# Statistics of two early tiles on ScalarE, an earlier first quantisation, and small weight scales in PSUM

### Which function is being tuned?

```python
xn = layernorm(x)                                  # (x - mean) / sqrt(var + 1e-5)
h = layernorm(xn) * gamma + beta
keys = h @ Wk.T + bk
values = h @ Wv.T + bv
a = exp((keys @ Wka.T + bka) / sqrt(256))
a = a / cumsum(a, axis=tokens)
attn = cumsum(a * keys, axis=tokens) * values
# feed branch: xn and Wf are quantised in blocks of 32 to a 6-bit grid
scale = max(abs(block)) / 7.5
q = nearest_on_grid(block / scale) * scale         # for xn and for Wf
out = x + attn + (q(xn) @ q(Wf).T + bf)
```

### What was edited?

The statistics of tiles 2 and 3 move from VectorE (`tile_stats`) to ScalarE, as a sum, a mean, a sum of squares about the mean, and a variance. VectorE only copies them into place. The second group of inverse roots becomes tiles 1 and 2, the third tile 3 alone. ScalarE normalises tile 2 instead of VectorE. On GpSimd, tile 0 is quantised ahead of the feed weight and ahead of the normalisation of tile 1. The score weights are scaled first, and the scales of the other three (`other_rows`) come after the roots of tiles 1 and 2. The folded bias and the spreading of the feed weight's maximum come after the first scores. Tile 1 is loaded ahead of the bias rows. Four small arrays of the weight scales lie in PSUM. The orders of steps 0, 1 and 2 are written anew on all engines, and steps from 3 on keep theirs.

```diff
+        row_max = small(320, 4, H)
+        row_pow = small(328, 4, H)
+        f_max = small(336, H, D // BLK)
+        f_scale = small(352, H, D // BLK)
...
-            if k in (FIRST, -1):
-                return k + 2, k + 3
-            if k == 0:
-                return 2, 4
+            if k <= 0:
+                return {FIRST: (0, 1), -1: (1, 3), 0: (3, 4)}[k]
...
                 if k == FIRST:          # TensorE
                     fold_weights()
-                    spread_top()
-                    fold_bias()
                 if k == -1:
                     turn_z(0)
                     turn_z(1)
                     turn_weights(ATT, G[1])
+                if k == 0:
+
+                    score(0)
+                    fold_bias()
+                    score(1)
+                    spread_top()
+                    turn_z(0)
+                    turn_z(1)
                     turn_weights(KEY, F[1])
-                if k == 0:
-
-                    score(0)
                     pe.wait_ge(s_coef, 1)
                     turn_weights(VAL, G[3])
-                    score(1)
-                    turn_z(0)
                     key(0)
-                    pe.wait_ge(s_wlo[KEY], 1)
                     turn_weights(FFN, F[1])
-                    turn_z(1)
                     key(1)
...
+                def early_sums(t):      # ScalarE
+
+                    act.wait_ge(x_in[t % UNROLL], 16 * (t // UNROLL) + 16)
+                    for j in range(J):
+                        ins = act.activation(unused[:, 0, j], xs[:, t, j], ACT.Identity, accum_out=x_sum[:, t, j:j + 1])
+                    ins.then_inc(early_stat, 1)
+
+                def early_means(t, made):
+
+                    act.wait_ge(early_stat, made)
+                    act.activation(early[:, t, :, 0], x_sum[:, t], ACT.Copy, scale=1.0 / D).then_inc(early_stat, 1)
+
+                def early_squares(t, made):
+
+                    act.wait_ge(early_stat, made)
+                    for j in range(J):
+                        ins = act.activation(unused[:, 1, j], xs[:, t, j], ACT.Square, scale=-1.0, bias=early[:, t, j, 0:1],
+                                             accum_out=x_sq[:, t, j:j + 1])
+                    ins.then_inc(early_stat, 1)
...
                     high(ATT, G[1])
+                    early_sums(2)
+                    early_means(2, 1)
+                    early_squares(2, 2)
+                    early_variances(2, 3)
                     guess()
                 if k == 0:
+                    weight(0)
+                    weight(1)
+                    d_high()
+                    early_sums(3)
+                    z_high_turned(0)
+                    z_high_turned(1)
                     high(KEY, F[1])
+                    log_sum(0)
+                    high(VAL, G[3])
+                    log_sum(1)
                     sum_beta(VAL, 4)
+                    share(0)
+                    take_keys(0)
+                    early_means(3, 5)
+                    high(FFN, F[1])
+                    share(1)
+                    normalise(0)
+                    normalise(1)
+                    normalise(2)
+                    normalise(3)
+                    take_keys(1)
+                    z_high()
+                    early_squares(3, 6)
+                    early_variances(3, 7)
+                    bias_high()
...
                 if k == 0:              # GpSimd
-                    normalise()
                     quantise(0)
                     dequantise(0)
+                    quantise_feed()
+                    normalise()
+                    scale_key_value()
+                    d_low(0)
                     split_bias()
+                    quantise(1)
+                if k == 1:
+                    weigh_keys()
+                    z_low(1)
+                    dequantise(0)
+                    attend()
                     d_low(0)
-                    quantise(1)
-                    dequantise(1)
+                    quantise()
+                    dequantise()
...
                 if k == -1:             # VectorE
+                    att_rows()
+                    block_max(1)
+                    block_scale(0, 1)
+                    z_low(0)
+                    block_scale(1, 1)
+                    z_low(1)
+                    block_scale(2, 1)
                     key_bias()
-                    att_rows()
-                    other_rows()
-                    z_low(0)
-                    z_low(1)
                     low(ATT, G[1])
                     tile_stats(1)
-                    score_key_coefs()
+                    ffn_scales(0)
                     tile_mean_var(1)
+                    ffn_scales(1)
+                    take_early(2)
+                    ffn_scales(2)
                     radicand(0)
                     radicand(1)
                     halve()
+                    score_coefs()
                     for s in range(5):
                         refine(s)
+                    other_rows()
+                    key_coefs()
...
-                    tile_stats(2)
...
-                    tile_stats(3)
...
-                    for s in range(5):
-                        refine(s)
-                    normalise()
-                    block_max()
```

More of the change, by code:

```diff
@@ L148, in build @@
         bn = sb("bn", [P, GROUP, J, 6])
+        x_sum = sb("x_sum", [P, GROUP, J])
+        x_sq = sb("x_sq", [P, GROUP, J])
+        early = sb("early_mean_var", [P, GROUP, J, 2])
+        unused = sb("unused", [P, 2, J, D], F16)
         rad_ln = sb("rad_ln", [P, 2, GROUP, J])
@@ L199, in build @@
         s_coef = sem("coef_ready")
+        s_key_coef = sem("key_coef_ready")
         x_in = [sem(f"x_in{k}") for k in range(UNROLL)]
@@ L204, in build @@
         aggr_done = sem("aggr_done")
+        early_stat = sem("early_stat")
+        early_taken = sem("early_taken")
         rad_step = sem("rad_step")
@@ L312, in _ @@
             rows_in(w_nat[VAL], wv, s_w[VAL])
+            load(1, 1, 1)
             sp.dma_start(bias_f32[:, 0], bf.rearrange("(a d) -> a d", a=1).broadcast_to((P, D))).then_inc(s_bias_in, 16)
@@ L316, in _ @@
                     sp.dma_start(b_col[:, m, :], src.rearrange("(h p) -> p h", p=P)).then_inc(s_cols, 16)
-            for n in range(1, 8):
+            for n in range(2, 8):
                 if n >= UNROLL:
@@ L477, in turn_z @@
                     elif k == 0:
-                        wait(pe, diff_done, 2)
-                    turn_tiles(T if f == 0 else G[2], [z[:, (k + 1) % 2, j, f * P:(f + 1) * P] for j in range(J)], zt_done)
+                        pe.wait_ge(s_up, 1)
+                    turn_tiles((T, G[2] if k < 0 else F[0])[f], [z[:, (k + 1) % 2, j, f * P:(f + 1) * P] for j in range(J)], zt_done)
                 def turn_back(pair):
@@ L614, in z_high_turned @@
                     wait(act, zt_done, 2 * (k + 1) + 1 + f)
-                    copy(z_turned[:, k + 1, 0, :, f], (T if f == 0 else G[2])[:].rearrange("p (j t) -> p j t", j=J), zhi_first)
+                    copy(z_turned[:, k + 1, 0, :, f], (T, G[2] if k < 0 else F[0])[f][:].rearrange("p (j t) -> p j t", j=J), zhi_first)
                 def z_high():
@@ L648, in take_keys @@
                         wait(act, pooled_done, 2 * (n - 2) + 1 + h)
+                        if k == 0 and h == 0:
+                            act.wait_ge(s_key_coef, 1)
                         act.activation(keys[:, k % 2, h], G[2 * h + 1][:], ACT.Identity, bias=key_bias_col[:, h:h + 1],
@@ L661, in log_sum, with early_variances @@
                         act.activation(sums[:, k % 2, h], sums[:, k % 2, h], ACT.Ln).then_inc(lns_done, 1)
+                def early_sums(t):
[12 more added lines that the diff above has]
+                    ins.then_inc(early_stat, 1)
+                def early_variances(t, made):
+                    act.wait_ge(early_stat, made)
+                    act.activation(early[:, t, :, 1], x_sq[:, t], ACT.Copy, scale=1.0 / D).then_inc(early_stat, 1)
                 def share(h):
@@ L671, in normalise @@
                         if j == 0:
-                            wait(act, z_coef, n + 3 if k < 0 else (n + 2) // GROUP + 3)
+                            wait(act, z_coef, n + 3 if k < 0 else 2 if k == 0 else (n + 2) // GROUP + 3)
                             wait(act, q_done, n + 1)
@@ L678, in normalise, with guess @@
                             ins.then_inc(z_done, 1)
[L681 to L685, removed]
+                def guess(back=0):
+                    if grouped(k - back) and runs(n - back, 3):
+                        lo, hi = grouped(k - back)
+                        c = groups_before(n - back, k - back)
                         wait(act, rad_step, 2 * c + 2)
@@ L713, in step @@
                     high(ATT, G[1])
+                    early_sums(2)
+                    early_means(2, 1)
+                    early_squares(2, 2)
+                    early_variances(2, 3)
```

(195 more changed lines are left out.)

34 lines of the change are left out of this document (5 added, 29 removed).

### What did one profiled run look like?

The page is one execution under the profiler, slowest core; times in us unless marked ns, Lnnn a source line. Parts: engine busy times, 40 slices in busy tenths (PEclk is TensorE's granted clock), DMA queues, the critical chain, the costliest instruction groups (busy, mean ns, idle before and its releaser), DMA issues.

```text
span 428.8 us, 7798 instructions
## 1 busy us (share of the span) xinstructions
PE 395.2 (92%) x2293; PEld 233.8 (55%) x2293; DVE 387.9 (90%) x803; ACT 324.8 (76%) x511; POOL 379.7 (89%) x215
## 2 busy tenths in 40 slices
PE   4568259999999999999999999999999999999996
PEld 3433035566656655555556665556555666666564
DVE  3797999999999999999999999999999998888675
ACT  2455557888788888888888888888788888888650
POOL 2566858899999999999999999999999999999952
PEclk9999587999999999999999999999999999999999
DMA  6902256679898787777778887777765556767642
GB/s 184 325 18 51 69 127 110 178 177 179 195 196 193 145 184 174 173 177 176 179 169 192 196 196 181 149 174 180 178 168 131 125 136 148 148 147 149 147 99 99
DMA packets 165396, 67.76 MB, mean 158 GB/s; under 512 B 131200, under 2 KB 165376, under 8 KB 165376
## 3 DMA queue, kind: packets, MB, share of 16 engines
q1 hardware_dynamic: 165376, 67.52, 67.7%
HBM read 18.22 MB, written 16.78 MB: 82 GB/s over the span
## 4 chain that ended last, share of the span: by engine, by line
PE 81%; DVE 13%; ACT 3%; DMA 1%; issue 1%; POOL 0%; SPq 0%; DVEq 0%; POOLq 0%; ACTq 0%
PE product L448 15%; PE product L450 15%; PE product L449 15%; PE result_bank L489 7%; PE result_bank L467 6%; PE result_bank L466 6%; PE result_bank L468 6%; PE result_bank L460 3%; PE turned L448 3%; PE turned L450 3%; PE turned L449 3%; DVE bn L1003 3%; DVE sums L1064 2%; DMA xs<-in_L_attn_hidden_states 1%; DVE z L1127 1%
## 5 line engine op out<-in xcount | busy, mean ns | idle before, releaser
L448 PE MATMUL product<-z_turned,w_hi 128*128 128x512 f16 x320 | 123.1, 385 | 9.8 <-ACT keys L649 9.0
L449 PE MATMUL product<-z_turned,w_hi 128*128 128x512 f16 x320 | 123.1, 385 | 0.0
L450 PE MATMUL product<-z_turned,w_lo 128*128 128x512 f16 x320 | 122.9, 384 | 0.0
L1064 DVE TENSOR_TENSOR_SCAN sums<-w,zero_bank 128x512 f32<-128x512 f32 x64 | 77.3, 1209 | 0.8 <-ACT w L642 0.8
L1078 DVE TENSOR_TENSOR_SCAN pooled<-keys,zero_bank 128x512 f32<-128x512 f32 x64 | 76.8, 1201 | 0.1
L855 POOL TENSOR_TENSOR keys<-keys,w 128x1024 f32<-128x1024 f32 x32 | 75.7, 2366 | 0.0
L466 PE MATMUL result_bank<-w_hi,d_turned 128*128 128x256 f16 x256 | 70.1, 274 | 0.0
L467 PE MATMUL result_bank<-w_hi,d_turned 128*128 128x256 f16 x256 | 70.0, 273 | 0.0
L468 PE MATMUL result_bank<-w_lo,d_turned 128*128 128x256 f16 x256 | 69.9, 273 | 0.0
L842 POOL TENSOR_TENSOR d_parts<-xd,d_parts 128x1024 f16<-128x1024 f32 x32 | 68.3, 2136 | 1.1 <-ACT d_parts L598 1.1
L675 ACT ACTIVATE z<-xs,z_bias,rs 128x256 f32 (+1 forms) x120 | 67.4, 589 | 2.1 <-DVE z_bias L1051 2.1
(11 more groups left out here) (109 smaller groups left out, 652.9 us busy)
## 6 DMA issues: line engine op xcount, KB each, us to landing
xs<-in_L_attn_hidden_states SPq DMA_DIRECT2D x32, 512.0 KB, 4.6
result<-xs SPq DMA_DIRECT2D x31, 512.0 KB, 4.8
d_turned<-d_parts SPq DMA_TRANSPOSE x32, 4.7
result<-xs SPq DMA_DIRECT2D x2, 256.0 KB, 2.2
z_turned<-z_parts SPq DMA_TRANSPOSE x30, 4.4
wka_nat<-in_L_attn_Wka SPq DMA_DIRECT2D x1, 256.0 KB, 2.9
w_nat<-in_L_attn_Wk SPq DMA_DIRECT2D x1, 256.0 KB, 3.1
w_nat<-in_L_ffn_weight SPq DMA_DIRECT2D x1, 256.0 KB, 6.0
```

Source lines behind the costliest of these rows:

```text
L448: pe.matmul(bank[:], w_hi[m][:, f, rows], turned[:, 0, :, f], start=(f == 0), stop=False)
L449: pe.matmul(bank[:], w_hi[m][:, f, rows], turned[:, 1, :, f], start=False, stop=False)
L450: last = pe.matmul(bank[:], w_lo[m][:, f, rows], turned[:, 0, :, f], start=False, stop=(f == H - 1))
L1064: dve.tensor_tensor_scan(sums[:, k % 2, h], w[:, k % 2, h], zeros, 0.0, ALU.add, ALU.add).then_inc(sum_done, 1)
```

### How long did it take before?

| what | value |
|---|---|
| median of three runs | 431.36 us (431.03 to 431.72) |
| the profiled execution, its own time | 430.57 us |
| the profiled execution, its span | 428.8 us |
| mean granted clock of TensorE | 0.978 of full speed |
| TensorE (PE) busy | 395.2 us, 92% of the span |
| VectorE (DVE) busy | 387.9 us, 90% |
| GpSimd (POOL) busy | 379.7 us, 89% |
| ScalarE (ACT) busy | 324.8 us, 76% |

### What happened to the run time?

The edit hardly moved the run time (+0.42%).

The changed kernel took 432.5 us (median of 8 runs, 431.96 to 433.71), and the kernel before, in runs beside it, 430.8 us (429.9 to 431.72). The ratio is 1.0042, 95% interval 1.0026 to 1.0057: slower by 0.4%, about 1.75 us. The profiled executions have spans of 430.2 us after and 428.8 us before.

A forecast was written before the change was run, and what follows sets the result against it. VectorE was taken as the limit ahead of the regular stretch, TensorE within it. Pauses of 9.0 + 4.5 us and some slow-clock work, less 3 us, gave about 10.5: 431.4 - 10.5 = 420.9 us, 8 in 10 within 413.5 to 426.5.

The forecast's parts named there:

- the regular stretch: From 78.2 us to the tail: TensorE never pauses, GpSimd is close behind; the change leaves it alone and moves its start.
- The weight scales come near 26 us instead of 19.65: Scales of key, value and feed weights come later, so the keys of tile 0 come a few microseconds later.
- About 8.5 us of work leave VectorE: Ahead of the steady part, VectorE loses 2 x 1.40 us of statistics, 0.6 for aggregates and 5.13 for z of tile 2.
- ScalarE's passes cost some 3.6 us a tile: Two passes of four instructions for each of tiles 2 and 3, about 0.45 us each, plus 2.1 us for z.
- The next `attn` follows a GpSimd step of 11.8 us and some waits later, near 68 us: GpSimd's second attend, after one near 50 us, was to fall near 68 us, where it was 78.2.
- 9.0 + 4.5 us of TensorE's pauses go: Before the steady part, TensorE's idle 8.98 us for the keys and 4.47 us for attn were to go.
- Some slow-clock work goes: An unsized gain, summed with the pauses, less 3 us for later weights and ScalarE's new queue: about 10.5 us.
- The strongest way to end slower: Weight scales 7 us later, tile 1's keys beyond 51.3 us, steady part 3 us later: 434 us; slower by over 0.2%: 0.06.

### Why was the prediction wrong?

The forecast was 420.9 us with a range of 413.5 to 426.5, and the changed kernel took 432.5 us, against 430.8 before. The main cause of the measured outcome is the order of the queues ahead of the regular stretch, above all a late place on VectorE. TensorE turns `attn` back (the start of each of its steps) 9.0 us earlier in step 2, and only 0.06 us earlier in step 3. The block maxima of tile 3, from which its quantisation scales are made, were taken at 70.81 us although their input was complete at 54.4 us, and GpSimd waited 5.67 us for the scales, with its product `attn` behind that in its queue. With those maxima and scales moved up to right behind the first residual of VectorE's step and nothing else changed, the kernel took 427.8 us, 4.8 us less, which is faster than before (ratio 0.9932, interval 0.9915 to 0.9948).

The second part is read from the traces and was not tested by a run. The change puts GpSimd's `attn` of step 1 ahead of three instructions that stood ahead of it before, the low part of tile 1 and the quantisation and dequantisation of tile 2. So 6.0 us of the early start was work put off to behind it.

Point by point:

- *TensorE never pauses in the regular stretch, so the start of that stretch is what counts.* Right. TensorE was busy 250.0 of 250 us after, as before. In all eight profiled kernels 338.2 to 338.7 us lie between the end of TensorE's step 3 and the end of the span, so the place of that end decides the time.
- *The weight scales come near 26 us instead of 19.65.* Near: they were ready at 26.98 us.
- *About 8.5 us of work leave VectorE.* Right for what was taken off: the statistics of tiles 2 and 3 and z of tile 2 had measured 8.6 us. But VectorE's busy time fell only from 387.9 to 382.9 us. Five other instructions that now run beside GpSimd's work took 4.0 us more together, and one that no longer does took 1.0 us less. What mattered more is that the freed time lay in the wrong place. VectorE was busy 13.27 us of the 14 from 36 to 50 us before and 7.83 us after, with 4.99 us of its idle time in one wait for ScalarE's statistics of tile 3, and 14.19 of 16 us in the next window. With VectorE making those statistics itself (and tile 3's block maxima early) the kernel took 426.4 us against 427.8.
- *ScalarE's passes cost some 3.6 us a tile, it gives the keys of tile 1 near 44.6 us, and GpSimd's `attn` falls near 50 us.* The passes took about 4.2 us a tile. The keys came at 47.2 us and `attn` began at 52.13, late by 2.6 and 2.1 us. The mechanism was right, and TensorE turned back 9.0 us earlier than before, at 54.56 us.
- *The next `attn` follows a GpSimd step of 11.8 us and some waits later, near 68 us.* This is the step that failed. It began at 76.76 us, 24.6 us after the one before instead of 18. The 11.8 us is the work of a step of the regular stretch. Here GpSimd had 17.7 us of work between the two products, since the new order puts three instructions behind the first, and 6.9 us of waits, where the forecast left room for 6.2 without naming any. In the five kernels with tile 3's block maxima early the work is the same (17.7 to 17.8 us), with 2.2 to 3.7 us of waits. The 5.67 us wait for the scales comes from VectorE: the change moves tile 3's block maxima from step 1 into the late part of step 2, and this was not followed. The 78.2 us that the forecast set against 68 is TensorE's turning back; the product itself began at 76.81 us before.
- *9.0 + 4.5 us of TensorE's pauses go.* The first, for the keys, fell to 2.08 us, and the second went. But new ones of 4.32 us, for the keys of the next step, and of 5.60 us, for the next `attn`, stood behind them. The sum took pauses as gone that had moved one step on.
- *Some slow-clock work goes.* It did from 36 to 66 us, where the mean granted clock rose from 0.76 to 0.90. But it fell from 1.00 to 0.88 in the stretch up to 36 us, and from 1.00 to 0.86 in step 3, which took 13.84 us instead of 11.89. In the profiled executions these 1.95 us are why the kernel ended slower and not the same, as the turning back of step 3 began at 78.17 us after and 78.23 before. One execution of each kernel shows it, and the clock differs between executions.
- *The strongest way to end slower* named the weight scales 7 us later and ScalarE's queue delaying the keys of tile 1. The scales were 7.3 us later, but those keys came 4.2 us earlier than before, not later. A shorter ScalarE queue in step 2, with the copy of the dequantised tile behind the keys, gave 432.0 us. TensorE's pause for the keys went, and one of 3.99 us for VectorE's residual took its place.

The Trainium skill, PSUM — Partial Sum Buffer, section Engine vs sequencer instructions, says that the queues of ScalarE, VectorE and GpSimd are strictly first in, first out. By that rule, the trace agrees: GpSimd's `attn` needed nothing of tile 3 and its last input, ScalarE's copy of the values, was ready at 73.28 us, yet it began only after the 5.67 us wait and two instructions on tile 3, at 76.76 us, and at 72.88 us where that wait was removed.

Of the 11.6 us between forecast and measurement the profiled executions account for 10.7: 8.8 in the start of step 3's `attn` and 1.95 in the slow clock. What remains open is what sets the waits that are left once the scales are early. VectorE is then full in steps 1 and 2 (15.79 of 16 us), and `attn` waits 2.48 us for ScalarE's copy of the values, which stands behind z of tile 4 and so behind the roots that VectorE makes late in step 2. Statistics of tiles 4 and 5 put into VectorE's idle time gave 426.2 us, so a gain there is likely, though its interval just overlaps that of the kernel without them. It was not settled which of the two sets the rest. No kernel was tried that puts the copy of the values first, and none with GpSimd's old order of step 1.

### What carries over to other kernels?

When work is moved between engines in the filling of a pipeline, follow each in-order queue through to the point where the regular stretch begins, and look above all at instructions that the diff moves later: here a cheap one of 1.2 us whose input had long been ready held a whole queue. Add up the work between two products from the new order, and not from the regular step: what comes early because other work was put behind it is not a gain. Time freed on the limiting engine is worth little if it turns into a wait in front of that engine's own full stretch. A large lead in an early window is not a result: read the start of the first step of the regular stretch in both traces, and how fast the clock is there.

### What did the runs show of the hardware?

Some of VectorE's instructions were much longer beside GpSimd's than elsewhere. In the kernel before, z of tile 2 was four equal instructions of 128x256, and they took between 399 and 2423 ns (5.13 us together) while GpSimd ran two products. In the changed kernel an instruction of two columns took 1.36 us, starting just as a GpSimd product started:

```profile
22.43 1.05 POOL L847 TENSOR_TENSOR f_q<-w_nat,f_inv 128x512 fp8e4<-128x512 f32 x1
...
22.53 1.36 DVE L1041 TENSOR_SCALAR att_bias<-bias 128x2 f32<-128x2 f32 x1
```

The same instruction took 0.17 us in the kernel before, where no GpSimd instruction ran. The Trainium skill, SBUF — State Buffer, section Who interferes with whom, says that VectorE and GpSimd share a port pair by an exclusive lock, which VectorE's two-port modes hold for a whole instruction, and that a VectorE instruction with two SBUF inputs contends with a GpSimd instruction that reads SBUF. The trace agrees for this instruction, a `tensor_scalar`, and for `pool_unit`, two SBUF inputs, 1.00 us beside a GpSimd product against 0.15 us before.

The lower clock cost as much as a real wait. The same step 3 of 72 recorded matmuls took 11.88 to 11.89 us in three kernels, at a mean granted clock of 1.00, and 13.56 to 14.34 us in the other five, at 0.82 to 0.87. The length of TensorE's pauses ahead of it does not sort them: after pauses of 4.27 and 1.08 us and of 5.18 and 1.64 us the step ran at full clock, after pauses of 2.57 and 2.51 us it did not. What moved the clock is not shown.
